# Opening of a three-layer graph network: order of GpSimd's work, masks of layer 0 on GpSimd, two later waits of GpSimd

## The edit

- `compare` goes from DVE to POOL. It was one DVE instruction with a ready tile `far` (MASKED off the diagonal); it is now one tensor_scalar of 128x512 and four affine_selects of 128x128 on POOL. `far` is gone. The masks of units 1 and 2 lie in the halves of `res2`, which is idle then.
- The high parts of W1 and W2 are made by ACT. POOL makes only the low parts: W1's after the dots of unit 2 (`sj_blocks_done`), W2's after `first_h_low`.
- `x_low(1..3)` goes from POOL to DVE.
- The sum of rows for `c1_rows` and `scale_residual(0)` go from the end of POOL's `start()` into its `first_step()`, behind W2's low part.
- The order of the first loads changes: W1 is issued once the first group of `x` is in, groups 2 and 3 are loaded apart, the wait on `bias_attn` stands only before its use.
- DVE's list in the opening is reordered, and the transposed block of unit 1 goes to `res2`.
- In all steps with scores, POOL's `shift_residual(t+1)` of the last layer waits for `leaky_minimum(t+3)`, and so does the subtraction in `split_piece`.

```diff
@@ sync @@
             def start():
                 load_x(0, 1, x_in[0])
                 load_adj(0)
+                sp.wait_ge(x_in[0], 16)
                 load_x(1, 1, x_in[1])
                 load_adj(1)
+                sp.wait_ge(adj_landed, 16)
+                load_adj(2)
+                load_x(2, 1, x_in[2])
+                sp.wait_ge(adj_second_in, 16)
+                load_adj(3)
...
-                load_x(2, 2, x_in[2])
-                for tile, src in ((g1_rows, g1), (c1_rows, beta1), (b2_rows, b2)):
+                store_mask(0)
+                store_mask(1)
+                store_mask(2)
+                load_x(3, 1, x_in[3])
+                spread_sj(2)
+                for tile, src in ((c1_rows, beta1), (b2_rows, b2), (g1_rows, g1)):
@@ gpsimd @@
+            def compare(u):
...
+                mask = mask_of(u)
+                pool.tensor_scalar(mask, adj_second[:, :] if second else adj_in[:, :], 0.0, MASKED,
+                                   ALU.is_le, ALU.mult).then_inc(compared, 1)
+                hold(pool, compared, u + 1)
+                for b in range(G):
+                    tok = slice(b * N, (b + 1) * N)
+                    last = pool.affine_select(out=mask[:, tok], in_=mask[:, tok], compare_op=ALU.not_equal, fill=0.0,
+                                              base=0, pattern=[[-1, N]], channel_multiplier=1)
+                last.then_inc(blocked_done, 1)
...
             def split_w1():
-                pool.wait_ge(w1_in, 16)
-                split(w1_raw[:, :, :], w1_hi[:, :, :], w1_lo[:, :, :], 0, w1_hi_done, w1_split)
+                pool.wait_ge(sj_blocks_done, 1)
+                pool.wait_ge(w1_hi_done, 1)
+                pool.tensor_tensor(w1_lo[:, :, :], w1_raw[:, :, :], w1_hi[:, :, :].bitcast(F32), ALU.subtract
+                                   ).then_inc(w1_split, 1)
 
             def split_w2():
-                pool.wait_ge(w2_in, 16)
-                split(w2_raw[:, :, :], w2_hi[:, :, :], w2_lo[:, :, :], 0, w2_hi_done, w2_split)
-
-            def split_piece(l, which, j):
+                pool.wait_ge(ht_lo_done, 1)
+                pool.wait_ge(w2_hi_done, 1)
+                pool.tensor_tensor(w2_lo[:, :, :], w2_raw[:, :, :], w2_hi[:, :, :].bitcast(F32), ALU.subtract
+                                   ).then_inc(w2_split, 1)
+
+            def split_piece(u, l, which, j):
...
                 pool.tensor_copy(piece_hi[:, :], part).then_inc(piece_hi_done, 1)
+                hold(pool, leaky_done, u + 4)
                 hold(pool, piece_hi_done, n + 1)
...
             def start():
...
+                compare(0)
+                compare(1)
+                compare(2)
                 split_w1()
                 scales(0, close=False)
-                x_low(1)
+                compare(3)
+
+            def first_step():
+                split_w2()
                 pool.wait_ge(rows_in, 16 * N_ROWS)
                 pool.tensor_tensor(c1_rows[:, :, :], c1_rows[:, :, :], b2_rows[:, :, :], ALU.add).then_inc(c1_done, 1)
                 scale_residual(0)
-                split_w2()
-
-            def first_step():
                 scales(1, close=False)
-                x_low(2)
                 shift_residual(0)
                 scale_residual(1)
                 scales(2, close=False)
-                x_low(3)
+                compare(4)
                 shift_residual(1)
+                pool.wait_ge(rows_late, 32)
...
                 if ahead and add:
+                    if scores:
+                        hold(pool, leaky_done, t + 4)
                     shift_residual(t + 1)
                 if out:
                     normalise3(t - 2)
                 if piece is not None:
-                    split_piece(*piece)
+                    split_piece(t, *piece)
+                if dots and not known:
+                    compare(t + 4)
@@ scalar @@
                 act.wait_ge(x_in[0], 16)
+                act.dma_start(w1_raw[:, :, :], W1[0, :, :].rearrange("(k p) f -> p k f", p=P)).then_inc(w1_in, 16)
                 x_high(0)
+                softmax_numerators(0)
                 act.dma_start(w2_raw[:, :, :], W2[0, :, :].rearrange("(k p) d -> p k d", p=P)).then_inc(w2_in, 16)
-                softmax_numerators(0)
                 pt_high(0)
+                act.wait_ge(w1_in, 16)
+                act.activation(w1_hi[:, :, :], w1_raw[:, :, :], ACT.Copy).then_inc(w1_hi_done, 1)
                 act.wait_ge(x_in[1], 16)
                 x_high(1)
                 act.wait_ge(cols_mm, 1)
                 act.activation(cols[:, :], ps_hid[2][:, 0:L * (KF + 2 * KD)], ACT.Copy).then_inc(cols_done, 1)
+                act.wait_ge(w2_in, 16)
+                act.activation(w2_hi[:, :, :], w2_raw[:, :, :], ACT.Copy).then_inc(w2_hi_done, 1)
                 normalise1(0)
@@ vector @@
-                dve.wait_ge(attn_in, 48)
+                dve.wait_ge(attn_in, 32)
                 source_dots(0, 0)
                 own_dots(0, G)
                 own_scores(0, G)
-                source_dots(1, 0)
-                compare(0)
                 masked_scores(0)
                 leaky_minimum(0)
                 x_low(0)
+                source_dots(1, 0)
...
-                compare(1)
                 masked_scores(1)
                 leaky_minimum(1)
                 own_dots(2, G)
                 own_scores(2, G)
-                compare(2)
                 masked_scores(2)
                 leaky_minimum(2)
-                source_dots(3, 0)
+                x_low(1)
                 invert_sums(1)
                 first_h_low()
                 pt_low(1)
+                source_dots(3, 0)
```

More of the change, by code:

```diff
@@ L144, in gnn_layers_resnorm_kernel @@
         rows_in = sem("rows_in")
+        rows_late = sem("rows_late")
         attn_in = sem("attn_in")
-        x_in = [sem("x_in_0"), sem("x_in_1"), sem("x_in_2_3"), sem("x_in_4_7")]
+        bias_in = sem("bias_in")
+        compared = sem("compared")
+        x_in = [sem("x_in_0"), sem("x_in_1"), sem("x_in_2"), sem("x_in_3"), sem("x_in_4_7")]
         x_late = sem("x_late")
@@ L221, in gnn_layers_resnorm_kernel @@
         LAST = (L - 1) * NG
-        N_ROWS = 5
+        N_ROWS = 3
         N_COLS = 3
@@ L252, in col, with mask_of @@
             return params[:, bass.ds(layer(u), 1), c]
+        def mask_of(u):
+            if isinstance(u, int) and u in (1, 2):
+                return res2[:, (u - 1) * T:u * T]
+            return blocked[:, :]
         def flat(tile):
@@ L346, in store_mask @@
                 hold(sp, blocked_done, u + 1)
-                sp.dma_start(masks[bass.ds(u, 1), :, :].rearrange("o p f -> p (o f)"), blocked[:, :]
+                sp.dma_start(masks[bass.ds(u, 1), :, :].rearrange("o p f -> p (o f)"), mask_of(u)
                              ).then_inc(mask_stored, 16)
@@ L398, in store_z @@
                 sp.wait_ge(z1_blocks_done, u)
-                sp.dma_start(z_parts, res1[:, :]).then_inc(z1_stored, 16)
+                sp.dma_start(z_parts, (res2 if isinstance(u, int) and u == 1 else res1)[:, :]).then_inc(z1_stored, 16)
             def load_zt(u):
@@ L527, in _ @@
         def _(pool):
[L528 to L538, removed]
+            def compare(u):
+                second = isinstance(u, int) and u in (1, 3)
+                if second:
+                    pool.wait_ge(adj_second_in, 16 * (u + 1) // 2)
+                elif isinstance(u, int) and u < 4:
+                    pool.wait_ge(adj_landed, 16 * (u + 2) // 2)
+                else:
+                    pool.wait_ge(adj_landed, 16 * (u - 1))
+                if isinstance(u, int) and u < 4:
+                    need(pool, neg_scores_done, (0, 0, 0, 1)[u])
+                    need(pool, mask_stored, (0, 0, 0, 48)[u])
+                else:
+                    need(pool, neg_scores_done, u)
+                    hold(pool, mask_stored, 16 * u)
+                mask = mask_of(u)
[7 more added lines that the diff above has]
+                last.then_inc(blocked_done, 1)
@@ L630, in start @@
             def start():
-                for tile, value in ((ident, 0.0), (far, MASKED)):
-                    pool.memset(tile[:, :], value).then_inc(ident_done, 1)
+                pool.memset(ident[:, :], 0.0).then_inc(ident_done, 1)
                 pool.memset(minus_half[:, :], -0.5).then_inc(norm_const, 1)
@@ L636, in start, with first_step @@
                     pool.memset(res2[:, i:i + 1], 0.0).then_inc(free, 1)
[L637 to L640, removed]
+                pool.wait_ge(ident_done, 1)
+                pool.affine_select(out=ident[:, :], in_=ident[:, :], compare_op=ALU.not_equal, fill=1.0, base=0,
+                                   pattern=[[-1, P]], channel_multiplier=1).then_inc(ident_done, 1)
                 pool.wait_ge(norm_const, 1)
+                compare(0)
+                compare(1)
+                compare(2)
                 split_w1()
                 scales(0, close=False)
```

(46 more changed lines are left out.)

21 lines of the change are left out of this document (4 added, 17 removed).

## What the kernel has to compute

```python
mask = adj.astype(f32) + eye(128) > 0
x0 = x
for l in range(3):
    si, sj = x @ attn_w[l, :256], x @ attn_w[l, 256:]
    scores = si[:, :, None] + sj[:, None, :] + attn_b[l]
    scores = where(scores >= 0, scores, 0.2 * scores)
    attn = softmax(where(mask, scores, -inf))
    h = layernorm(x + attn @ x, g1[l], beta1[l])
    ff = gelu(h @ W1[l] + b1[l]) @ W2[l] + b2[l]      # 256 -> 1024 -> 256
    x = layernorm(h + ff, g2[l], beta2[l])
y = layernorm_without_scale(x0 + x)
```

## Baseline

| What | us |
|---|---|
| Median of 3 runs (lowest, highest) | 1282.62 (1277.32, 1286.33) |
| Profiled execution: its time | 1278.3 |
| Profiled execution: its span | 1276.2 |
| PE busy | 1193.7 (94%) |
| DVE busy | 1108.2 (87%) |
| ACT busy | 1065.5 (83%) |
| POOL busy | 753.9 (59%) |
| First hidden products (PE, L1306) start | 44.03 |
| Low part of h for unit 0 (DVE, L1016) starts | 55.62 |
| One dot of 128x256 on DVE (L866), at 11.95 | 0.42 |
| One masked sum of 128x128 on DVE (L936), median of 184 | 0.344 |
| One mask of 128x512 on DVE (L912), median of 14 | 0.649 |
| POOL copy of all of W1 (L536), 128x2048, at 14.01 | 2.10 |
| ACT copy of 128x1024 (L700), at 7.06 | 1.06 |

### One profiled run, no edit

One profiled execution on the slowest core, in us unless ns is written; L12 is line 12 of the kernel. 1 busy time (PEld: TensorE's weight loads), 2 busy tenths in 40 slices (PEclk: granted clock), 3 DMA queues, 4 the chain that ended last, 5 costly groups with the idle time before them and its releaser, 6 DMA issues.

```text
span 1276.2 us, 27240 instructions
## 1 busy us (share of the span) xinstructions
PE 1193.7 (94%) x7697; PEld 1068.6 (84%) x7697; DVE 1108.2 (87%) x2983; ACT 1065.5 (83%) x1916; POOL 753.9 (59%) x584
## 2 busy tenths in 40 slices
PE   1379999999999999999999999999999999999994
PEld 1268889889989988988988998998898888888984
DVE  6898989988898887988898888887999999999755
ACT  1467998989999998898899999998888888888862
POOL 2462664664464464556556446435587888788786
PEclk9988999999999999999999999999999999999997
DMA  6515452232221253223222212134323332333221
GB/s 211 157 43 175 133 173 92 91 115 80 83 80 51 70 192 127 94 83 96 71 90 90 69 67 74 61 133 134 100 85 117 104 110 83 129 101 102 85 90 58
DMA packets 120000, 130.71 MB, mean 102 GB/s; under 512 B 13913, under 2 KB 98173, under 8 KB 119933
## 3 DMA queue, kind: packets, MB, share of 16 engines
q1 hardware_dynamic: 118188, 127.55, 31.3%
q10 hardware_dynamic: 1744, 2.36, 0.5%
HBM read 83.51 MB, written 46.37 MB: 102 GB/s over the span
## 4 chain that ended last, share of the span: by engine, by line
PE 63%; DVE 15%; issue 7%; ACT 7%; DMA 2%; DVEq 1%; POOL 1%; SPq 1%; ACTq 0%; POOLq 0%
PE ps_hid L1306 23%; PE ps_hid L1310 12%; PE ps_mlp L1327 8%; PE ps_mlp L1332 8%; PE ps_mlp L1328 8%; DVE neg_scores L936 4%; PE ps_mix L1237 4%; DVE dot_junk L866 2%; DVE neg_scores L946 2%; ACT X L723 1%; ACT ps_hid L771 1%; ACT act_hi L774 1%; DMA sj_parts<-sj_blocks 1%; DVE ht_lo L1025 1%; ACT zt_raw L757 1%
## 5 line engine op out<-in xcount | busy, mean ns | idle before, releaser
L1327 PE MATMUL ps_mlp<-w_hi,act_hi 128*128 128x256 f32 x1536 | 372.7, 282 | 0.0
L1328 PE MATMUL ps_mlp<-w_lo,act_hi 128*128 128x256 f32 x1536 | 368.4, 279 | 0.0
L1033 DVE TENSOR_TENSOR act_lo<-ps_hid,act_hi 128x512 fp32r<-128x512 f32 x384 | 262.3, 683 | 110.4 <-ACT act_hi L774 108.7
L312 POOL TENSOR_TENSOR X<-X,g_rows 128x1024 f32 (+1 forms) x46 | 120.5, 2619 | 345.7 <-ACT X L723 345.7
L771 ACT ACTIVATE ps_hid<-ps_hid,cols 128x512 f32<-128x512 f32 x384 | 253.5, 660 | 70.0 <-PE ps_hid L1310 48.6
L1328 PEld LDWEIGHTS ps_mlp<-w_lo,act_hi 128*128 128x128 f32 x1536 | 288.9, 188 | 2.2
L1327 PEld LDWEIGHTS ps_mlp<-w_hi,act_hi 128*128 128x128 f32 x1536 | 288.7, 188 | 2.1
L1310 PE MATMUL ps_hid<-ht_lo,w_hi 128*128 128x512 f32 x768 | 245.3, 401 | 19.8 <-DVE ht_lo L1016 10.8
L1306 PE MATMUL ps_hid<-ht_hi,w_hi 128*128 128x512 f32 x768 | 248.5, 405 | 9.1 <-DVE act_lo L1033 7.1
L1306 PE MATMUL ps_hid<-ht_hi,w_lo 128*128 128x512 f32 x768 | 243.3, 398 | 0.0
L774 ACT ACTIVATE act_hi<-ps_hid 128x512 fp32r<-128x512 f32 x384 | 229.7, 598 | 12.1
(11 more groups left out here) (81 smaller groups left out, 1911.1 us busy)
## 6 DMA issues: line engine op xcount, KB each, us to landing
z_parts<-res SPq DMA_DIRECT2D x47, 512.0 KB, 2.6
zt_raw<-z_parts SPq DMA_DIRECT2D x188, 128.0 KB, 2.9
sj_rows<-sj_parts SPq DMA_DIRECT2D x46, 256.0 KB, 5.1
blocked<-masks SPq DMA_DIRECT2D x32, 256.0 KB, 5.2
w_raw<-in_x_dram SPq DMA_DIRECT2D x15, 512.0 KB, 3.7
out_dram<-w_raw SPq DMA_DIRECT2D x15, 512.0 KB, 3.0
X<-in_x_dram SPq DMA_DIRECT2D x5, 1024.0 KB, 7.5
masks<-blocked SPq DMA_DIRECT2D x16, 256.0 KB, 5.0
```

The costliest lines, as they stand in the source:

```text
L312: eng.tensor_tensor(by_graph(xg(u)), by_graph(xg(u)), rows4(g2_rows, u), ALU.mult).then_inc(x_step, 1)
L1033: dve.tensor_tensor(act_lo[:, c, :], ps_hid[c % 3][:, :], act_hi[:, c, :].bitcast(F32), ALU.subtract).then_inc(act_lo_done, 1)
L1327: pe.matmul(dst, act_hi[:, c, tok], w2_hi[:, c, :], start=(c == 0), stop=False)
L1328: pe.matmul(dst, act_hi[:, c, tok], w2_lo[:, c, :], start=False, stop=False)
```

## Forecast, written ahead of the run

PE was taken to bound the steady steps, DVE's stalls beside POOL the opening. Stalls of 13.7 us, masks of about 2 and an estimated 3, less 2 taken back, gave about 17 us: 1265 us, range 1256 to 1276.

## On the chip

The kernel now needs 2.4% less time.

The kernel after took 1249.99 us (median of 4 runs, 1248.65 to 1251.87). The ratio to the kernel before is 0.9757, with a 95% interval of 0.9721 to 0.9792. The kernel before had a median of 1282.5 us in that comparison and of 1278.03 us (17 runs) and 1277.61 us (7 runs) in the two later ones. The profiled executions have spans of 1276.2 and 1250.0 us, which is 26.1 us before rounding, and this is what the traces have to account for.

A forecast was written before the change was run, and what follows sets the result against it.

The forecast's parts named there:

- three stalls, of 4.28, 5.12 and 4.26 us: DVE's opening: a dot beside W1's subtraction, four masked sums and the leaky step held by POOL; removal saves 13.7 us.
- the early dots: DVE's opening: dots no longer wait for the bias row; with smaller stalls beside x's old subtraction, estimated at 3 us.
- about 17 us net at the first full hidden product: Opening: the first full hidden product comes about 17 us earlier, after 2 us taken back for DVE's subtractions of x.
- Nearly all of which PE keeps: After the opening: PE keeps nearly all of the about 17 us, since later steps are bound by PE.
- the steady steps end on PE and little can be won there: From about 130 us on: PE works almost without gaps, so little can be won; no size given.
- the two later waits should cost nothing: Last layer: POOL is busy 298 of 410 us, so its 27% slack holds a few us of wait per step.
- The rival in the prediction: Waits cost 1.5 us in each of 13 steps, opening gains only 10 us: about 1292 us; slower by over 1%: 0.05.

## Review

### Why the prediction was right in part and wrong in its size

**The main cause of the measured outcome** is that DVE's masked sums and leaky steps, which read two inputs in SBUF and on which PE's next work hangs, no longer stand still beside POOL's work on whole tensors. This was so in the opening and, which the prediction left out, in the steps as well. The opening gave 16.9 of the 26.1 us between the profiled executions and the steps 9.2. In the kernel before, holding the two weight subtractions, the sum of rows and the first scaling of the residual until DVE was past the work that they had held took it from 1278.0 to 1266.3 us. Taking the two later waits out of the kernel after took it from 1250.0 to 1259.6 us. The stalls themselves were halved and moved rather than removed. Counted as what DVE's long instructions take over the median of their form, they still come to 15.5 us up to unit 2 (30.8 before). Behind 130 us the masked sums' 31.3 us above their median fell to 0.4, while the dots' for si rose from 1.3 to 11.1.

**The opening came nearly as forecast.** The prediction named three stalls, of 4.28, 5.12 and 4.26 us, the early dots, and about 17 us net at the first full hidden product. That product started at 38.15 us instead of 56.86, 18.7 earlier, and 16.9 us were left when the opening was over. The dots started at 7.55 instead of 10.56 us. One detail was off: the stall of 5.12 us came beside POOL's sum of rows, its first scaling of the residual and its copy of W2, of which the copy reads one tensor, and not beside a weight subtraction. And a wait that the prediction did not have, 3.90 us of DVE for ACT, which had waited for POOL's masks and W1's subtraction, was made up for: in front of the low part of h the stalls fell by some 16.5 us, more than the 13.7 of the three named. The Trainium skill, page "SBUF — State Buffer", section "Who interferes with whom", says that a VectorE instruction with two SBUF inputs contends with a GpSimd one that reads SBUF, and that one with at most one SBUF input (outside the 2-port modes) does not. The traces agree: beside W1's subtraction a dot took 4.70 us before, and the reads of PSUM that stand there after took their usual 0.44 each (0.88 for two).

**"Nearly all of which PE keeps" held for a weaker reason than was given.** With the subtractions held and DVE's list reordered, the low part of h started at 39.3 us, 16 us earlier, but the kernel ended only 9.2 us ahead in span. POOL's remaining subtractions of x and residual work then held DVE in the second half of the opening, for 6.7 us between units 1 and 2 where it had been 1.5. A gain at the first product is no gain at the end by itself; which edit of the new kernel keeps it was not taken apart.

**The step that failed is "the steady steps end on PE and little can be won there", and with it "the two later waits should cost nothing", taken as the best they could do.** PE was busy for 403.85 of 410 us of the last layer, and I read this as a floor. But units followed each other at 25.3 us there before (24.9 after) and at 24.3 in the stretches of layers 0 and 1 that split no weights. The busy share hid it. Between units 18 and 26 PE has no idle time in either trace, and yet 195.9 us became 194.3. Added up from the trace, 48 masked sums from 900 to 1220 us took 32.9 us before, 0.69 each where 0.34 is the usual, as one in four was held, for up to 1.81 us. In the chain that ended last they are followed by the leaky step, ACT's exponentials and further work of ACT, and the low part of the activations, for which PE waits. These are PE's waits from 900 to 1220 us, before and after (us in total, times, longest):

```profile
PE ps_hid L1306 <- DVE act_lo L1033: 4.9, 9, 0.6
PE ps_hid L1331 <- DVE act_lo L1059: 1.8, 6, 0.5
```

With the waits the longest masked sum in the last layer is 0.35 us. They alone brought 8.5 us to the steps of the kernel before; taken away from the kernel after, they cost 7.5 us of span. The fact was at hand: the trace of the kernel before lists that line with the duration in ns (minimum, median, maximum) and the first and last start.

```profile
L936 DVE SCALAR_TENSOR_TENSOR neg_scores<-sj_rows,neg_si,blocked x184: 325/344/2451, 41.8 to 1181.4; 128x128 f32<-128x128 f32 x184
```

A maximum of seven times the median says that something holds the line. The maximum itself lies in the opening, which the prediction covered, but behind 130 us 27 more took 0.70 to 1.81 us.

**The rival in the prediction**, that the waits would eat POOL's slack in the last layer and end it slower, did not come. POOL was busy for 296.16 of 384 us there (77%, 73% before). It stood before its addition to the residual for 3.35 us in a step of that layer, and the units of the layer still followed each other sooner than before.

**The level.** Taken from 1282.62, the predicted gain was 17.6 us. The measured 1249.99 is 6 us below the range. The forecast of 1265 was 15.0 us too high. The steps' 9.2 us are what it lacked. Most of the rest is the level of before: its median was 1277.6 to 1278.0 in the two larger sets of runs, 4.6 to 5.0 us lower than in the first three, which had a spread of 9 us.

### What to carry to other kernels

Before calling a stage bound by its busiest engine, compare median and maximum duration of every line on the engines that feed it: a line with one shape and a spread from 0.34 to 2.45 us is being held by something. Then look which instruction of the other engine spans it, and let that one start behind the short chain (a wait of some 2 to 3 us on an engine with slack bought 0.24 to 0.31 us in each unit of layers 0 and 1 that splits weights, and 0.4 in those of the last layer). Undo one edit at a time afterwards: of the edits tried singly on the new kernel, the masks of the steps on POOL and the late place of W2's split bring nothing.

### What the runs showed of the hardware

**Either of the two engines can be the one that is held.** In the kernel after, DVE's subtraction for a low part of x started first and took its usual 1.22 us; POOL's work on a mask, which takes 1.94 us elsewhere, started 0.07 us later and took 2.94:

```profile
13.98 1.22 DVE L986 TENSOR_TENSOR x_lo<-X,x_hi 128x1024 fp32r<-128x1024 f32 x1
14.05 2.94 POOL L556 TENSOR_SCALAR res<-adj_second 128x512 f32<-128x512 int32 x1 [2.67 <-DMA adj_second<-in_adj_dram]
```

The other way round, with W2's subtraction put back early, POOL's started at 40.71 us and a dot of 0.42 us that started 0.27 us later took 4.81. The Trainium skill has this on the page "SBUF — State Buffer", section "Who interferes with whom": "Issue order, not op shape, decides who blocks." These two cases agree. In a third the starts lie too close to tell: POOL's sum of rows started at 35.51 us and took 2.93, and DVE's subtraction for a low part of x started at 35.52 and took its usual 1.22.

**Not every instruction of POOL holds DVE for as long as it runs.** In the kernel after, POOL's power of 8 elements a partition took 1.68 us, and the dots that started inside it took their usual time:

```profile
27.43 1.68 POOL L598 TENSOR_TENSOR scratch<-scratch,minus_half 128x8 f32<-128x8 f32 x1
27.55 0.41 DVE L906 SCALAR_TENSOR_TENSOR dot_junk<-X,wi_rows 128x256 f32<-128x256 f32 x1
```

POOL's work on a mask, from int32, held the dots for a part of its time at most. Of 57 dots that started inside one in the kernel after, the longest took 0.83 us and the median 0.41:

```profile
7.68 2.09 POOL L556 TENSOR_SCALAR blocked<-adj_in 128x512 f32<-128x512 int32 x1 [6.14 <-DMA adj_in<-in_adj_dram]
...
8.65 0.41 DVE L906 SCALAR_TENSOR_TENSOR dot_junk<-X,wj_rows 128x256 f32<-128x256 f32 x1
```

The Trainium skill, page "SBUF — State Buffer", section "Terms", says that the pair of ports is held for the full instruction. By these rows it is not held for 1.68 us in the first case, nor for 2.09 in the second. Spans on POOL are rough, so the trace can't say for how long it was.

**One tensor can hold as well, and the mask is dear on POOL.** POOL's copy of 128x2048 with one input held a dot for 2.10 us (0.42 alone) in the kernel before:

```profile
14.01 2.10 POOL L536 TENSOR_SCALAR w_hi<-w_raw 128x2048 fp32r<-128x2048 f32 x1 [12.07 <-DMA w_raw<-in_L_gnn_W_dram]
...
14.28 2.10 DVE L866 SCALAR_TENSOR_TENSOR dot_junk<-X,wj_rows 128x256 f32<-128x256 f32 x1
```

The mask's tensor_scalar from int32 takes 1.94 us for 128x512, about as long as that copy of four times the elements (1.90 to 2.10 us), and its four affine_selects 1.03 to 2.25. DVE makes the mask in 0.65.
